# Scan stage of a decoder: sums by accumulating transpositions, side work cut in pieces and moved between engines

**Profiler page.** How to read it: one execution, slowest core, us unless ns; L and a number is a source line. 1 busy time by engine, 2 the same in 40 slices (tenths; PEclk the granted TensorE clock), 3 DMA queues, 4 the chain that set the end, 5 groups by cost and what they waited for, 6 DMA issues and landing times. The chain is left out here.

```text
span 2190.9 us, 35893 instructions
## 1 busy us (share of the span) xinstructions
PE 1801.7 (82%) x14362; PEld 1173.0 (54%) x14362; DVE 1305.4 (60%) x1725; ACT 1015.0 (46%) x1759; POOL 732.3 (33%) x464
## 2 busy tenths in 40 slices
PE   2699689779879969889988899587888988768987
PEld 1467358457547727667766678134444444413555
DVE  4644544554364459899898996246655445434775
ACT  5445445545544545545555554224444444421433
POOL 0057046235405617567756768012210000000000
PEclk9699699779869959999999999659989788975997
DMA  5000000000000010000000000000000000000000
GB/s 218 6 1 1 6 5 1 6 6 0 6 6 1 1 58 1 1 1 1 1 1 1 1 1 1 30 1 2 1 2 1 1 1 1 2 0 1 4 10 11
DMA packets 4846, 21.93 MB, mean 10 GB/s; under 512 B 656, under 2 KB 1808, under 8 KB 3216
## 3 DMA queue, kind: packets, MB, share of 16 engines
q1 hardware_dynamic: 4688, 19.63, 2.5%
HBM read 18.58 MB, written 1.05 MB: 9 GB/s over the span
## 5 line engine op out<-in xcount | busy, mean ns | idle before, releaser
L1468 POOL TENSOR_TENSOR mb_hc<-mb_st,mb_cr 128x1024 f32<-128x1024 f32 x128 | 315.7, 2472 | 189.1 <-DVE mb_st L1558 165.3
L1558 DVE TENSOR_TENSOR_SCAN mb_st<-mb_da,psum 128x1024 f32<-128x1024 f32 x128 | 290.4, 2278 | 44.9 <-PE psum L1247 34.7
L1271 PEld LDWEIGHTS psum<-mb_hc,pack_const 128*128 128x128 f32 x2048 | 256.9, 199 | 31.0 <-issue 25.3
L1271 PE MATMUL psum<-mb_hc,pack_const 128*128 128x128 f32 x2048 | 263.5, 284 | 0.0
L1130 POOL TENSOR_TENSOR ffn_hl<-ffn_h,ffn_hh 128x512 fp32r<-128x512 f32 x128 | 164.8, 1289 | 140.3 <-ACT ffn_hh L1034 140.0
L913 POOL TENSOR_TENSOR moe_hl<-moe_h,moe_hh 128x512 fp32r<-128x512 f32 x64 | 82.6, 1316 | 338.6 <-ACT moe_hh L902 338.6
L1075 DVE SCALAR_TENSOR_TENSOR ffn_h<-psum,pack_ffn,ffn_s 128x512 f32<-128x512 f32 x128 | 95.7, 750 | 156.0 <-ACT ffn_s L1044 151.1
L1247 PE MATMUL psum<-mb_dg,mb_dut 64*128 64x256 f32 x1024 | 154.6, 422 | 28.7 <-DVE mb_st L1558 28.3
L1384 ACT ACTIVATE mb_da<-mb_dt,decay 128x512 f32<-128x512 f32 x256 | 169.4, 712 | 0.3 <-DVE mb_st L1558 0.2
L1330 ACT ACTIVATE mb_cr<-psum 128x512 f32<-128x512 f32 x128 | 76.0, 594 | 178.4 <-PE psum L1256 172.4
L1044 ACT ACTIVATE ffn_s<-psum,pack_ffn 128x512 f32<-128x512 f32 x128 | 87.9, 689 | 111.7 <-PE psum L638 111.6
(11 more groups left out here) (372 smaller groups left out, 3859.3 us busy)
## 6 DMA issues: line engine op xcount, KB each, us to landing
landed<-pack_experts_dram SPq DMA_DIRECT2D x8, 1024.0 KB, 8.1
pack_cross<-pack_cross_dram SPq DMA_DIRECT2D x1, 3086.0 KB, 10.0
pack_setup<-pack_setup_dram SPq DMA_DIRECT2D x1, 1313.0 KB, 6.8
Xin<-xT_dram SPq DMA_DIRECT2D x5, 256.0 KB, 2.7
pack_last<-pack_last_dram SPq DMA_DIRECT2D x1, 1088.5 KB, 5.2
out_dram<-tokens SPq DMA_DIRECT2D x4, 256.0 KB, 2.0
pack_mamba<-pack_mamba_dram SPq DMA_DIRECT2D x1, 894.0 KB, 8.9
pack_const<-pack_const_dram SPq DMA_DIRECT2D x1, 631.5 KB, 4.0
```

The source lines that it names most:

```text
L1271: ins = matmul(k.ps[6 + t][:, p * PAIR:(p + 1) * PAIR], w["ident"], parts[:, :, t, n, :], start=False, stop=i >= 2 * SLOTS - GN and n == G ...
L1468: nc.gpsimd.tensor_tensor(four(hC[:, u % STR, :]), four(st[:, u % STR, :]), by, ALU.mult).then_inc(read, 1)
L1558: nc.vector.tensor_tensor_scan(st[:, u % STR, :][:, way], a[:, way], x[:, way], 0.0, ALU.mult, ALU.add).then_inc(ran, 1)
```

**Timings so far.**

| What | us |
|---|---|
| median time of three runs | 2192.2 |
| profiled execution, its time | 2192.7 |
| profiled execution, its span | 2190.9 |
| first to last start of the 128 scans (L1558) | 808.4 to 1363.4 |
| scans, 128, busy | 290.4 |
| weighings on GpSimd (L1468), 128, busy | 315.7 |
| summing matmuls (L1271), 2048, busy; their weight loads | 263.5; 256.9 |
| the eight 96x512 differences (L1510), mean | 2.48 |
| the 48 convolution updates (L1492), mean | 1.55 |
| VectorE waiting for the projection (ahead of L1502), eight times | 27.0 |

**Task.**

```python
def _mamba_dir(xz, conv_w, conv_b, x_proj_w, dt_proj_w, dt_proj_b, A_log, Dp):
    x, z = jnp.split(xz, 2, axis=1)
    x = jax.nn.silu(_causal_conv(x, conv_w, conv_b))
    x_dbl = jnp.einsum('bdl,ed->bel', x, x_proj_w)
    dtv, Bm, Cm = x_dbl[:, :DT_RANK], ...
    dtv = jax.nn.softplus(jnp.einsum('brl,dr->bdl', dtv, dt_proj_w) + dt_proj_b[None, :, None])
    # per step: h = exp(dt*A)*h + (dt*u)*B ; y = sum over 16 states of h*C
    return _selective_scan(x, dtv, -jnp.exp(A_log), Bm, Cm, Dp, z)
y = out_f + out_b[..., ::-1]
x = _layernorm(x + jnp.einsum('bdl,od->blo', y, out_proj_w))
```

**Modification.** The sum over states uses the weighed states as the stationary operand and the identity as the moving one, marked as a transposition, and accumulates the turned result; GpSimd writes its product in an order in which each state's 128 columns lie together. At a chunk's end VectorE copies the turned sums to SBUF, TensorE turns them back (`turn_back`), and VectorE adds the skip term. VectorE's copy of the projection is split: ScalarE copies the 8 rank rows (`cut`), VectorE reads B and C and their difference from PSUM (`part`). ScalarE takes the rate with its bias, VectorE its bounded copy straight from PSUM. GpSimd forms dt*u and sets the decay resets (`drive`). The convolution goes in four pieces in slots 0 to 3 instead of two in slots 0 and 1. Most side work moves one to three slots later, center, mean and norm of a chunk go to the phase behind, and the loop runs 14 slots longer. Feed, decay, scan and the buffers are as before.

The core of the diff (the schedules of TensorE, ScalarE and `use`, which go with VectorE's at its end, are left out):

```diff
-    END = UNITS + 12
+    END = UNITS + 26
...
                 pe.wait_ge(read, u + 1)
-                parts = hC[:, u % STR, :].rearrange("p (b t n l) -> p b t n l", b=2, t=2, n=GN)
+                parts = hC[:, u % STR, :].rearrange("p (t n c) -> p t n c", t=2, n=GN)
                 for t in range(2):
                     for n in range(GN):
-                        ins = matmul(k.ps[6 + t][:, p * PAIR:(p + 1) * PAIR], w["ident"], parts[:, :, t, n, :], start=False,
-                                     stop=i >= 2 * SLOTS - GN and n == GN - 1, skip_group_check=True)
+                        ins = matmul(k.ps[6 + p // 2][:, p % 2 * 256 + t * P:p % 2 * 256 + (t + 1) * P], parts[:, t, n, :],
+                                     w["ident"], is_transpose=True, start=False, stop=i >= 2 * SLOTS - GN and n == GN - 1,
+                                     skip_group_check=True)
                 ins.then_inc(added, 1)
+
+            def turn_back(c, t):
+                pe.wait_ge(acc_read, 2 * c + 2)
+                take_side(f"back{t}", c)
+                for p in range(NPAIR):
+                    ins = nc.tensor.transpose(side[:, p * PAIR:(p + 1) * PAIR], yT[:, p, t * P:(t + 1) * P], w["ident"])
+                ins.then_inc(put, 1)
...
+            def cut(q):
+                act.wait_ge(put, use["xproj", q] + 1)
+                if q:
+                    act.wait_ge(put, use["rate1", q - 1] + 1)
+                copy(low[96:104, :], side[96:104, :]).then_inc(cutd, 1)
+
+            def take_rate(q, t):
+                act.wait_ge(bounded, 2 * q + t + 1)
+                if q:
+                    act.wait_ge(stepd, 2 * q)
+                if q % 2 == 0:
+                    act.wait_ge(zacted, q + 2)
+                nc.scalar.activation(raw[:, t, :], side, ACT.Identity, bias=w[f"dtb{q % 2}"][:, t:t + 1]).then_inc(got, 1)
+
...
                 if u >= STR:
                     pool.wait_ge(added, u - STR + 1)
-                four = lambda a: a.rearrange("p (b t c) -> p b t c", b=2, t=2)
-                by = cR[:, g % CR, 2 * p:2 * p + 2].rearrange("p b n l -> p b (n l)").unsqueeze(2).to_broadcast([P, 2, 2, GN * SEQ])
-                nc.gpsimd.tensor_tensor(four(hC[:, u % STR, :]), four(st[:, u % STR, :]), by, ALU.mult).then_inc(read, 1)
+                by = cR[:, g % CR, 2 * p:2 * p + 2].unsqueeze(2).to_broadcast([P, 2, 2, GN, SEQ])
+                nc.gpsimd.tensor_tensor(hC[:, u % STR, :].rearrange("p (t n b l) -> p b t n l", t=2, n=GN, b=2),
+                                        st[:, u % STR, :].rearrange("p (b t n l) -> p b t n l", b=2, t=2, n=GN), by,
+                                        ALU.mult).then_inc(read, 1)
 
+            def drive(q, t):
+                pool.wait_ge(stepd, 2 * q + t + 1)
+                if q:
+                    pool.wait_ge(put, use["turn1", q - 1] + 1)
+                nc.gpsimd.tensor_tensor(DU[:, t, :], DT[:, q % 2, t, :], U[:, t, :], ALU.mult).then_inc(dud, 1)
+                pool.wait_ge(dud, 2 * q + t + 1)
+                nc.gpsimd.memset(DT[:, q % 2, t, (SEQ - 1 if q % 2 else 0)::SEQ], BIG).then_inc(ready, 1)
+
             for u in range(-SLOTS, UNITS):
...
+                if ph + 1 < PH and s in (11, 12):
+                    drive(ph + 1, s - 11)
                 if u >= 0:
                     weigh(u)
...
-            def convolve(q, t):
+            def convolve(q, t, half):
                 d, c = q % 2, q // 2
                 cw, dst = w[f"convw{d}"], groups(conv[:, t, :])
                 tap = lambda j: pad[:, t, :, 6 - j:6 - j + SEQ] if d else pad[:, t, :, j:j + SEQ]
-                dve.wait_ge(got, use[f"x{t}", c] + 1)
-                if q:
-                    dve.wait_ge(acted, 2 * q)
-                link(ts(dst, tap(0), cw[:, t, 0:1], None, ALU.mult))
-                for j in range(1, 4):
-                    ins = stt(dst, tap(j), cw[:, t, j:j + 1], dst, ALU.mult, ALU.add)
-                    if j < 3:
-                        link(ins)
-                ins.then_inc(conved, 1)
-
-            def cut(q):
+                if half == 0:
+                    dve.wait_ge(got, use[f"x{t}", c] + 1)
+                    if q:
+                        dve.wait_ge(acted, 2 * q)
+                    link(ts(dst, tap(0), cw[:, t, 0:1], None, ALU.mult))
+                    link(stt(dst, tap(1), cw[:, t, 1:2], dst, ALU.mult, ALU.add))
+                else:
+                    link(stt(dst, tap(2), cw[:, t, 2:3], dst, ALU.mult, ALU.add))
+                    stt(dst, tap(3), cw[:, t, 3:4], dst, ALU.mult, ALU.add).then_inc(conved, 1)
+
+            def part(q):
                 dve.wait_ge(put, use["xproj", q] + 1)
                 if q:
-                    dve.wait_ge(put, use["rate1", q - 1] + 1)
                     dve.wait_ge(splitd, q)
-                nc.vector.tensor_copy(low[:, :], side[0:104, :]).then_inc(got, 1)
-
-            def split(q):
-
-                dve.wait_ge(got, use["xproj", q] + 1)
                 if q >= 2:
                     dve.wait_ge(rep, STATE * (q - 1))
-                link(nc.vector.tensor_copy(BC[:, q % 2, :], low[0:96, :]))
-                link(tt(low[0:96, :], low[0:96, :], BC[:, q % 2, :], ALU.subtract))
+                link(nc.vector.tensor_copy(BC[:, q % 2, :], side[0:96, :]))
+                dve.wait_ge(cutd, q + 1)
+                tt(low[0:96, :], side[0:96, :], BC[:, q % 2, :], ALU.subtract).then_inc(got, 1)
+
+            def split(q):
+
+                dve.wait_ge(got, use["xproj", q] + 1)
                 nc.vector.tensor_copy(BC[32:64, q % 2, :], low[32:64, :])
                 link(nc.vector.tensor_copy(mid[64:96, :], low[64:96, :]))
                 tt(BC[64:96, q % 2, :], low[64:96, :], mid[64:96, :], ALU.subtract).then_inc(splitd, 1)
 
...
+            def bound(q, t):
                 dve.wait_ge(put, use[f"rate{t}", q] + 1)
-                if q:
-                    dve.wait_ge(ready, 2 * q)
-                if q % 2 == 0:
-                    dve.wait_ge(zacted, q + 2)
-                ts(raw[:, t, :], side, w[f"dtb{q % 2}"][:, t:t + 1], None, ALU.add).then_inc(got, 1)
-
-            def bound(q, t):
-                dve.wait_ge(got, use[f"rate{t}", q] + 1)
                 if q >= 2:
                     dve.wait_ge(decayed, SLOTS * (q - 1))
-                ts(DT[:, q % 2, t, :], raw[:, t, :], 40.0, None, ALU.min).then_inc(bounded, 1)
+                ts(DT[:, q % 2, t, :], side, w[f"dtb{q % 2}"][:, t:t + 1], 40.0, ALU.add, ALU.min).then_inc(bounded, 1)
 
             def step(q, t):
 
                 dve.wait_ge(softd, 2 * q + t + 1)
-                link(tt(DT[:, q % 2, t, :], raw[:, t, :], DT[:, q % 2, t, :], ALU.max))
-                if q:
-                    dve.wait_ge(put, use["turn1", q - 1] + 1)
-                link(tt(DU[:, t, :], DT[:, q % 2, t, :], U[:, t, :], ALU.mult))
-                nc.vector.memset(DT[:, q % 2, t, (SEQ - 1 if q % 2 else 0)::SEQ], BIG).then_inc(ready, 1)
+                dve.wait_ge(got, use[f"rate{t}", q] + 1)
+                tt(DT[:, q % 2, t, :], raw[:, t, :], DT[:, q % 2, t, :], ALU.max).then_inc(stepd, 1)
...
             def read_sums(c):
                 dve.wait_ge(added, 2 * SLOTS * (c + 1))
+                if c:
+                    dve.wait_ge(put, use["back1", c - 1] + 1)
+                for h in range(2):
+                    nc.vector.tensor_copy(yT[:, 2 * h:2 * h + 2, :].rearrange("p a n -> p (a n)"), k.ps[6 + h]).then_inc(acc_read, 1)
+
+            def add_skip(c, t):
+                dve.wait_ge(put, use[f"back{t}", c] + 1)
                 dve.wait_ge(skipd, 4 * (c + 1))
                 if c:
                     dve.wait_ge(stored, c)
-                for t in range(2):
-                    tt(Y[:, t, :], k.ps[6 + t], SK[:, c % 2, t, :], ALU.add).then_inc(acc_read, 1)
+                tt(Y[:, t, :], side, SK[:, c % 2, t, :], ALU.add).then_inc(got, 1)
 
...
+                tail, late = ph > 0 and ph % 2 == 0, ph >= 2 and ph % 2 == 1
                 if tail and s == 2:
                     read_sums(c - 1)
-                if q < PH and s == 4:
-                    cut(q)
                 if tail and s == 5:
+                    add_skip(c - 1, 0)
+                if q < PH and s == 6:
+                    part(q)
+                if tail and s == 7:
+                    add_skip(c - 1, 1)
+                if q < PH and s in (8, 9):
+                    bound(q, s - 8)
+                if tail and s == 11:
                     residual(c - 1)
-                if q < PH and s in (6, 7):
-                    take_rate(q, s - 6)
                 if 0 <= u < UNITS:
                     scan(u)
                 if q < PH:
-                    if s in (0, 1):
-                        convolve(q, s)
-                    if s == 4:
+                    if s < 4:
+                        convolve(q, s // 2, s % 2)
+                    if s == 7:
                         split(q)
-                    if s in (6, 7):
```

(146 more changed lines are left out.)

**Predicted.** In the scan stage no single engine is full: VectorE paces units with side work, TensorE those without. 2192 - 49 (seven phases) - 3 (last phase) + 4 (tail) = 2144, given as 2143 us; range 2112 to 2170 us.

**After the run.** The kernel needs nearly the same time, 0.31% less.

| | Before | After |
|---|---|---|
| median, 20 runs each (us) | 2193.2 | 2188.8 |
| lowest to highest (us) | 2190.6 to 2203.9 | 2176.4 to 2197.4 |
| ratio, 95% interval | | 0.9969 [0.9954, 0.9983] |
| profiled execution, time; span (us) | 2192.7; 2190.9 | 2183.1; 2181.3 |
| first to last start of the scans (us) | 808.4 to 1363.4 | 807.7 to 1344.3 |

The kernel is 0.3% faster, 4.4 us by the medians, where 49 us were forecast. The profiled execution after is 5.7 us faster than the median of its kernel, so its 9.6 us are a favourable case. Its scan stage ends 13.8 us earlier (1382.7 to 1368.9 us); its last output stage, whose code is the same, is 3.0 us longer.

What follows compares the result with a forecast made beforehand.

Steps and rivals of the forecast that it cites:

- What the change takes off VectorE: Scan stage, each phase: two dt*u (4.9 us), most of a difference (2.0 us), copies and biases (about 2.5 us) leave VectorE.
- The convolution in four pieces: Scan stage, VectorE: updates in four pieces instead of two meet GpSimd's weighing more often, charged 3 us a phase.
- of VectorE's 6 us less a phase: Scan stage: VectorE's net saving a phase; with the free units' gain, about 7 us kept for each of seven phases, 49 us.
- 12 free units that gain under 0.2 us each: Scan-stage units without side work: TensorE's 3.17 us falls to about 2.4, but GpSimd then sets about 3.0 us.
- VectorE's wait for the projection should stay: Scan stage: the time VectorE waits for the projection was expected not to change.
- The turned sums: Scan stage, TensorE: a load takes 0.145 us, eight take 1.2 us, and TensorE's unit falls from 3.17 to about 2.4 us.

**Why the direction was right and the size wrong.**

The forecast was 49 us off the seven phases that carry side work, 3 us off the last phase, 4 us more at the stage's end, in all 2144, given as 2143 us. Measured were 12.6, 5.9 and 5.3 us in the profile, and 2188.8 us in the median, 0.9969 of before [0.9954, 0.9983].

**The main cause.** While GpSimd multiplies the states of a unit by C, VectorE's operations on two SBUF operands, and its SBUF casts, stand still. The change took some such operations away, but others moved into their place behind a scan and were held up instead, and of the time that VectorE was still spared half went into waits. With the GpSimd product cut to half its elements and nothing taken from VectorE, VectorE's busy time fell from 437.7 to 388.3 us and the seven phases from 495.2 to 430.7 us. The forecast's 49 us and the measured 12.6 are 36 us apart in these phases: 16 us in VectorE's busy time, which fell by 26 us and not by 42, and 21 us in its idle time, which grew by 14 us where 49 us needed it to fall by 7.

**What the change takes off VectorE: right.** The forecast had 9.4 us a phase for dt*u, the difference that is now read from PSUM, copies and biases. Over seven phases dt*u went from 38.2 us to nothing, the difference from 19.1 to 4.8 us, and copies and biases gave about 18 us: 10.1 us a phase.

**The convolution in four pieces: right.** The charge was 3 us a phase. Its operations took 76.3 us before and 96.3 us after in seven phases, 2.9 us a phase. With it put back in two pieces alone the phases took 485.8 instead of 495.2 us and the run 2178.9 us.

**The step that failed: "of VectorE's 6 us less a phase" I keep "about 7 us".** The 6 us counted new blocking for the convolution alone and let all other operations keep their durations. The small bf16 cast of the projection's split went from 0.42 to 2.48 us (14.5 us in all), the maximum ahead of dt*u from 9.3 to 17.0 us, the skip terms from 8.6 to 15.5 us: 29.1 us, or 4.2 us a phase. The cast alone took back the 14.3 us that the difference had saved. And the step of 6 to 7 us took all spared busy time for phase time, and more: with each convolution put back in two pieces, 13.7 us less busy time gave 9.4 us, about 0.7 us for each.

**"12 free units that gain under 0.2 us each": wrong.** The new schedule leaves four of 16 units of a phase without side work on VectorE, not 12. Over the seven phases VectorE waited for the scan's input for 20.6 us before and 21.2 us after, so the shorter sums gave nothing there.

**"VectorE's wait for the projection should stay": wrong in size.** It rose from 17.9 to 24.1 us, and a new wait of 9.7 us for the output product came in; idle time as a whole rose by 13.6 us. Both products are asked for in other slots than before, and no run moved the slots alone, so what made these waits is not shown. With the small cast freed of its block by an earlier place, its 14.5 us turned into 15.4 us of waiting for the rate product, and the phases took 4.2 us more. With dt*u put back on VectorE, 27 us of busy time cost 15.7 us of phase time.

**The turned sums: the sizes right, the worth small.** A weight load of the sums takes 0.158 us in the mean, eight a unit, where 0.145 us was forecast. In the last phase GpSimd sets the pace, as forecast: it is busy 40.75 of 41.40 us, and with each matmul that replicates C issued three times that phase grew by only 0.6 us. But a unit took 2.76 us and not 3.0, with scans in bursts of one every 2.2 to 2.3 us and waits between them, so the phase gained 5.9 us instead of 3. With the old sums put back alone the last phase lost 7.7 us, the time from the last scan to the stage's end won 3.7 us, the phases with side work changed by 1.6 us, and the run was not slower (0.9933 of before). TensorE had less to do and was granted a lower clock (0.85 instead of 0.92), and the projection's matmuls took 0.95 instead of 0.79 us in the mean. The mean clock does not explain that: with the old sums it was 0.93 and these matmuls took 1.01 us. One takes 0.59 us at full clock and 1.06 us at half, and over 1 us took 8 of 28 before, 20 after and 21 with the old sums; why half clock falls on them is not shown.

**What stays open.** The profile's 9.6 us and the medians' 4.4 us differ because the changed kernel's runs spread over 21 us. Where the spread arises was not isolated; between profiles the attention stage behind, with unchanged code, took 447 to 458 us, with half clock over 129 to 150 us of it. How the 7 us between the medians of the changed kernel and of the one with the old sums come about is open too: their profiled spans agree within 0.2 us, and the intervals of their ratios just touch. Whether the clock fell because TensorE had less to do or because its sums were now marked as transpositions, no run separates. What the lower clock costs the changed kernel was not isolated, nor what the later slots of the side work cost.

**What to carry to other kernels.**

Where GpSimd streams from SBUF beside a full VectorE, a piece of side work behind a scan pays for one GpSimd operation with its second operation that can be held up, whatever it is: count by slot, not by total, the operations that can be held up, keep a slot to one of them or put many together, and expect the blocking to move on to the next operation when one is taken away. One alone is safer, not safe: the maximum, now alone in its slot, still took 2.0 to 2.5 us in four of 14 cases. Before crediting VectorE's freed time, look at what it will wait for next. Taking load off an engine pays only in the stretches where that engine sets the pace: here the last phase, 5.9 us.

**What the runs showed of the hardware.**

A 32x512 cast from f32 to bf16 with both sides in SBUF took 0.42 us alone and 2.48 us behind the start of a GpSimd product, 1.40 us when that product had half the elements. An accumulating fp32 transposition of 128x128 is one instruction where the plain fp32 product is two: at full clock eight took 1.04 us, sixteen plain ones 1.95 us, and GpSimd wrote runs of 64 elements as fast as runs of 256 (2.49 and 2.47 us).
